# A Mamba scan block: the sum over state pairs is taken from GpSimd and put on VectorE

## The edit

GpSimd no longer clears `yac2` or adds to it; it only issues the store. VectorE writes the products of the first pair straight into the fp32 `yac2`, and for each of the seven other pairs it adds `tmpb` to `yac2` after its two multiplies. The waits of VectorE on GpSimd's semaphore `gv` go.

```diff
                                 vector.drain()
-                                if p >= 2:
-                                    vector.wait_ge(gv, gv_t(t - 1) + p - 1)
-                                elif t >= 1:
-                                    vector.wait_ge(gv,
-                                                   gv_t(t - 2) + NP - 1 + p)
+                                if p == 0:
+                                    for h in range(2):
+                                        vector.tensor_mul(
+                                            yac2[:, h * LOWN:
+                                                 (h + 1) * LOWN],
+                                            hb[:, h * L + LOWN:(h + 1) * L],
+                                            crg[gb % 2][
+                                                :, h * LOWN:(h + 1) * LOWN])
+                                    vector.drain().then_inc(ve, 1)
+                                    continue
                                 for h in range(2):
                                     vector.tensor_mul(
                                         tmpb[p % 2][:, h * LOWN:
...
                                             :, h * LOWN:(h + 1) * LOWN])
+                                vector.drain()
+                                vector.tensor_add(yac2[:, :], yac2[:, :],
+                                                  tmpb[p % 2][:, :])
                                 vector.drain().then_inc(ve, 1)
                             ldz.wait(vector, t)
-                            vector.wait_ge(gv, gv_t(t - 1) + NP)
...
                         for t in range(MT):
-                            if t >= 1:
-                                gpsimd.wait_ge(ve, ve_t(t - 1))
-                            gpsimd.memset(yac2[:, :], 0.0)
-                            gpsimd.drain()
-                            for p in range(NP):
-                                gpsimd.wait_ge(ve, ve_t(t - 1) + 1 + p + 1)
-                                gpsimd.tensor_add(yac2[:, :], yac2[:, :],
-                                                  tmpb[p % 2][:, :])
-                                gpsimd.drain().then_inc(gv, 1)
                             gpsimd.wait_ge(ve, ve_t(t))
                             ins = gpsimd.dma_start(
                                 out=y2_sp[t], in_=y2b[t % 2][:, :])
                             stt_.inc(ins, t)
-                            gpsimd.drain().then_inc(gv, 1)
                         stt_.wait_all(gpsimd, MT)
```

## What the kernel has to compute

```python
def step(h, inp):
    d_t, x_t, B_t, C_t = inp
    dA = jnp.exp(d_t[:, :, None] * negA[None])
    h = dA * h + (d_t * x_t)[:, :, None] * B_t[:, None, :]
    y_t = jnp.einsum('bdn,bn->bd', h, C_t)
    return (h, y_t)
...
y = y + x_ld * D[None, None, :]
y = y * _silu(z_bld)
```

## Where the time went without the edit

| | |
|---|---|
| time before, median of 2 runs | 10586.01 us (10547.74 to 10624.28) |
| the profiled execution's own time | 10552.75 us |
| its span, slowest core (core 7) | 10551.1 us |
| spans of the other cores | 10491.6 to 10535.8 us |
| VectorE busy, whole span | 7063.2 us (67%) |
| PE / ScalarE / GpSimd busy, whole span | 3158.2 / 2172.8 / 1795.0 us |
| VectorE busy in the 400 us from 7800 | 367.33 us |
| GpSimd / ScalarE busy in the same stretch | 94.28 / 107.27 us |

### Its profile

The page is one execution under the profiler, slowest core; times in us unless marked ns, Lnnn a source line. Parts: engine busy times, 40 slices in busy tenths (PEclk is TensorE's granted clock), DMA queues, the critical chain, the costliest instruction groups (busy, mean ns, idle before and its releaser), DMA issues. The chain is left out here.

```text
span 10551.1 us, 43229 instructions; the slowest of 8 cores (10491.6 to 10551.1 us)
## 1 busy us (share of the span) xinstructions
PE 3158.2 (30%) x11636; PEld 1217.7 (12%) x11636; DVE 7063.2 (67%) x3673; ACT 2172.8 (21%) x1565; POOL 1795.0 (17%) x1165
## 2 busy tenths in 40 slices
PE   0000000047795332222223322222322533233333
PEld 0000000023341111011101111111101211111111
DVE  0606144464420689888998889888898248887884
ACT  4040310322211222222222222222222000001000
POOL 0717101000001222222222222222222000000000
PEclk9999999998897666666666666666666766667777
DMA  8989678422243323333233333333332333445554
GB/s 288 319 304 317 245 258 260 166 70 72 72 159 118 125 106 125 114 115 118 107 114 112 114 115 111 121 115 115 116 115 105 111 104 128 151 151 191 190 187 165
DMA packets 403731, 1606.21 MB, mean 152 GB/s; under 512 B 45601, under 2 KB 94881, under 8 KB 356129
## 3 DMA queue, kind: packets, MB, share of 16 engines
q1 hardware_dynamic: 342434, 1376.89, 38.1%
q0 software_dynamic: 61056, 226.55, 5.5%
HBM read 1385.06 MB, written 218.10 MB: 152 GB/s over the span
## 5 line engine op out<-in xcount | busy, mean ns | idle before, releaser
L1189 DVE TENSOR_TENSOR_SCAN p_h<-p_da,p_u 128x4096 bf16<-128x4096 f32 x256 | 2225.2, 8692 | 20.5 <-issue 1.7
L1140 ACT ACTIVATE p_da<-p_e,nega 128x2048 f32<-128x2048 f32 x512 | 996.9, 1994 | 3331.5 <-DVEq L1205 3331.3
L1233 POOL TENSOR_TENSOR p_yac<-p_yac,p_tmp 128x2048 f32<-128x2048 f32 x256 | 1044.1, 4078 | 3327.5 <-DVEq L1205 3327.5
L1185 DVE TENSOR_TENSOR p_u<-p_p,p_brg 128x2048 bf16<-128x2048 bf16 x512 | 1456.6, 2884 | 94.9 <-DMA p_crg<-crep_sp 91.4
L1110 PE MATMUL p_psm<-p_tu,p_q1all 128*128 128x512 bf16 x2048 | 739.1, 540 | 1606.0 <-ACTq L1168 1606.0
L1110 PE MATMUL p_psm<-p_tg,p_q1all 128*128 128x512 bf16 x2048 | 585.7, 457 | 1683.0 <-DMA p_tg<-tern_g 1048.1
L686 PE MATMUL p_psin<-xnT,p_wb 128*128 128x512 bf16 x3072 | 738.9, 406 | 199.0 <-ACTq L711 180.2
L1411 PE MATMUL p_psd<-p_td,p_q3t 128*128 128x512 bf16 x2048 | 568.0, 411 | 310.0 <-DMA p_td<-tern_d 297.2
L1110 PEld LDWEIGHTS p_psm<-p_tu,p_q1all 128*128 128x128 bf16 x2048 | 256.7, 130 | 2088.4 <-issue 2037.4
L1110 PEld LDWEIGHTS p_psm<-p_tg,p_q1all 128*128 128x128 bf16 x2048 | 227.8, 113 | 2041.3 <-issue 1891.3
L253 DVE TENSOR_TENSOR pw_racc<-pw_racc,pw_rcol 128x1 f32<-128x1 f32 x96 | 15.3, 160 | 666.3 <-ACTq L245 666.3
(11 more groups left out here) (140 smaller groups left out, 4540.4 us busy)
## 6 DMA issues: line engine op xcount, KB each, us to landing
p_brg<-brep_sp SPq DMA_DIRECT2D x256, 1024.0 KB, 6.1
p_td<-tern_d SPq DMA_DIRECT2D x512, 512.0 KB, 5.4
pw_w<-w_gT SPq DMA_DIRECT2D x32, 4096.0 KB, 17.3
pw_w<-w_uT SPq DMA_DIRECT2D x32, 4096.0 KB, 17.0
pw_w<-w_dT SPq DMA_DIRECT2D x128, 1024.0 KB, 6.5
p_crg<-crep_sp SPq DMA_DIRECT2D x256, 512.0 KB, 7.2
p_wf<-w_in SPq DMA_DIRECT2D x64, 1024.0 KB, 5.8
tern_g<-pw_t POOLq DMA_DIRECT2D x256, 128.0 KB, 8.2
```

What stands on the lines that cost most here:

```text
L1140: scalar.activation(dab[p % 2][:, h * L:(h + 1) * L], ebuf[:, :], AF.Exp, scale=nega[:, t * DS + n: t * DS + n + 1])
L1185: vector.tensor_mul(ub[:, h * L:(h + 1) * L], pb[:, :], brg[gb % 2][:, h * L:(h + 1) * L])
L1189: vector.tensor_tensor_scan(hb[:, :], dab[p % 2][:, :], ub[:, :], 0.0, OP.mult, OP.add)
L1233: gpsimd.tensor_add(yac2[:, :], yac2[:, :], tmpb[p % 2][:, :])
```

## On the chip

Change in run time: -4.1%.

The kernel after the change takes 10155.71 us (median of 11 runs, 10101.1 to 10199.81), the kernel before 10580.28 us (median of 10 runs). The ratio is 0.959, with a 95% interval of 0.9559 to 0.9622: faster by 4.1%. The profiled execution of after took 10177.71 us; its slowest core is core 1, with a span of 10176.2 us.

What follows compares the result with a forecast made beforehand. VectorE was taken to bound the stage. Per tile, 31.1 us removed less 18.3 added gave 12.8, over 32 tiles about 410 us; from 10551 that gives about 10140, predicted as 10145 us, range 10070 to 10230.

Steps and rivals of the forecast that it cites:

- The sum: Over the stage: net 12.8 us saved per tile, 32 tiles, about 410 us off 10551.
- idle time before the D term: At each tile's end: VectorE's wait for GpSimd's last add, 4.39 us, goes.
- The stretch of the two B multiplies beside GpSimd's add: In seven pairs per tile: 3.82 us each is removed, 26.7 us per tile.
- The new add on VectorE: Seven adds of 2048 fp32 columns per tile: 2.44 us each from 2.29 plus drain, 17.1 us together.
- A drain of 0.15 us: After each new VectorE add: about 0.15 us on top of 2.29, giving 2.44 us.
- The first pair's C multiplies: In a tile's first pair: the two multiplies now write fp32 and may lose their speed, about 1.2 us more.
- The waits for loads at the start of a tile: At each tile's start: waits of 4.25 and 2.61 us stay, as they start from the tile's end.
- The rival: At the B multiplies: ScalarE's exponentials, 3.90 us, stretch them; time near 10995 us; slower by over 2% had chance 0.05.
- The step that was too narrow: At the B multiplies: the fast bf16 multiply cannot run while GpSimd adds, giving the 3.82 us stretch.

## Afterwards

### Why the prediction was right, and where its reason was too narrow

The main cause: GpSimd's add, which reads SBUF, and VectorE's multiplies, which have two inputs in SBUF, did not run at the same time, so the work "off" VectorE was on its path all along. Each of the two B multiplies of 2048 columns takes 1.22 us; with the 4.07 us add issued just ahead of them the pair took 6.18 us in place of 2.36. Taking the adds off GpSimd cut the B multiplies of the stage from 1456.6 to 604.2 us; putting adds of the same size back on GpSimd, on scratch data, brought them to 1455.2 us and the kernel from 10155.71 to 11120.09 us (one run).

**The sum.** The prediction said 10145 us, within 10070 to 10230; 10155.71 was measured. The forecast took 410 us off the stage. In the two profiled executions the stage became 409.0 to 439.9 us shorter on the eight cores, 429 in the mean, and VectorE's own rows give the upper end: B multiplies 604.2 - 1456.6 = -852.4, new adds +513.5, C multiplies (289.6 + 75.5) - 331.2 = +33.9, idle time before the D term 6.0 - 140.7 = -134.7, together -439.7 us. Where a core saved less, it waited longer for the loads at the start of its tiles: on core 5, which saved 409.0 us, these waits grew from 242.4 to 275.7 us, on core 7, which saved 439.9, from 251.7 to 253.2. That the kernel's time came within 11 us is in part luck: the forecast subtracted from the profiled span of 10551.1 us, 29 us under the median before of 10580.28, and its saving was too small, 410 us where the medians differ by 424.6; the two errors work against each other.

**Its terms.** The stretch of the two B multiplies beside GpSimd's add was put at 3.82 us for each of seven pairs of a tile, and all of it went. The new add on VectorE was estimated at 2.29 us from another two-input instruction with an fp32 input, and took 2.292. A drain of 0.15 us was added to each; the gap before the add is 0.08 us, and the gap between scan and C multiplies, where the wait on GpSimd had stood, shrank from about 0.15 to 0.08 us. Together a middle pair went from 16.67 to 15.15 us from one start of the B multiplies to the next, 1.52 us less where 1.38 was forecast. The first pair's C multiplies, which now write fp32, lost their speed as estimated: 2.36 in place of 1.29 us. The waits for loads at the start of a tile were forecast to stay, and did so nearly on most cores (4.25 and 2.61 us before, 4.21 and 2.74 after, in one tile each), but not on core 5. In VectorE's own work the forecast was thus low by 30 us in 440, in the small gaps, and longer load waits took some of this back on most cores; why those grew on core 5 was not tried.

**The rival.** That ScalarE's exponentials, which start in the same moment, stretch the multiplies was priced by the prediction at 10995 us. In the profile after they still start 0.16 us before the second pair's B multiplies and run 3.90 us, and the multiplies take 2.36 us. It was wrong.

**The step that was too narrow.** The prediction took it "that the fast bf16 multiply cannot run while GpSimd adds". The blocking is neither of the fast form nor of the multiply. In the kernel before with the input `pb` of the B multiplies in fp32, their slower form of 4.50 us per pair became 8.31 us beside the add, 3.81 us more, and the kernel took 11110.11 us (one run). In the kernel with the scratch adds the D term, 1284 ns alone, took 5138 ns with an add issued 0.02 us ahead of it. And with the kernel before changed so that GpSimd's adds start beside the scan, the scan kept its 8.69 us, the add behind it took 12.48 us, and the C multiplies behind the add 4.85 in place of 1.29 us: 10542.08 us, 0.4% under the kernel before. Had the narrow reason held, that kernel would have taken about 9,720 us (10577 less 7 x 3.82 x 32). Both reasons gave the same sum for this change, because it left GpSimd with no adds at all; they part as soon as one moves the adds.

**The reason in its wider form.** In the kernel after, two GpSimd memsets of a scratch tile at the moment of each old add, 3.6 us together, left the multiplies at 2.36 us and the kernel at 10135.21 us, ratio 0.9583 against the 0.959 of the change. So neither GpSimd's being busy nor its writes block; what the add does beyond the memset is read SBUF, and that is taken to be what blocks, though an add and a memset differ in their operation too. No GpSimd instruction that reads a single input was run beside a multiply, nor any VectorE instruction with one input beside the add; VectorE's one-column memset, with none, kept its 0.06 us when it started 0.04 us after the add.
The Trainium skill, "SBUF — State Buffer", section "Who interferes with whom", states it so: a VectorE instruction with two SBUF inputs contends with a GpSimd instruction that reads SBUF, not with one that only writes it, the ports that the two share are an exclusive lock, and the order of issue decides who blocks. This case's traces agree: stretches of 3.82 us (fast form), 3.81 (slow form) and 3.85 (D term), an add held behind a scan issued 0.06 us earlier (12.48 us), one held behind a multiply issued 0.17 us earlier (4.98 us), none with memsets.

**Why it pays at all.** Off VectorE's path GpSimd's slower add would be free. On it, the add cost VectorE 3.82 us for 4.07 us of GpSimd's work, and VectorE does the same in 2.29.
The Trainium skill, "GPSIMD Engine Reference", section "Elementwise — side-by-side cycle accounting", gives 4497 ns against 2293 ns for an fp32 add of N=2048; here GpSimd's add, with one bf16 input, took 4078 ns and VectorE's 2292.

**What the profiled spans hide.** The two spans differ by 374.9 us only. The slowest core after (core 1) began the stage at 3580.4 us, 75.0 us later than before. In the products ahead of it, from 2600 to 3200 us, the mean granted clock of TensorE, a mix of its levels of 2.4 and 1.2 GHz, was 0.76 of full speed against 0.89. What TensorE had done until then hardly tells the two apart: 9.22 us of work in the first 1600 us of either execution, then 336 us in the next 1000 against 323 before. Only core 0 shows the same, 0.77 and 79.8 us later; the six others had 0.88 or 0.89 there and began from 18.8 us earlier to 49.7 us later, so the clock is not all that moves the start: core 2 had 0.89 and began the 49.7 us later. Core 7 had 0.89 and its span was 459.6 us shorter than before. The code of those stages is the same in both kernels, so this is no effect that a trace ties to the change; why one core is granted less than another was not tried.

### What to carry to other kernels

Before work is given to GpSimd to unload VectorE, look at what VectorE runs beside it: beside the instructions with two SBUF inputs tried here (multiplies in both forms, the D term, the scan) an add on GpSimd took 3.6 to 3.9 us of its 4.07 from VectorE, at each of the moments tried, and then the 2.29 us add on VectorE beats the 4.07 us one on GpSimd. The sign in a profile is a group whose smallest and median durations are nearly equal while its largest is many times that (here 1210, 1224 and 5091 ns: of two multiplies only the first is stretched), beside an instruction of GpSimd that starts at the same moment. A memset, which only writes, cost VectorE nothing and can stay on GpSimd.

### What the runs showed of the hardware that was not expected

- A GpSimd add behind a scan waits the scan out: 12.48 us from start to end, for an add that takes 4.07 us where nothing held it. The busy time of GpSimd in the profile (2892.7 us for 256 adds in the kernel with the adds beside the scan, 1044.1 before) is then mostly waiting.
- The stretch is nearly equal, 3.81 to 3.85 us, for a VectorE instruction in the fast form, in the slow form, and for a three-operand one (the D term), and nearly the whole of the add's 4.07 us.
- Two multiplies of 1024 columns from bf16 inputs into an fp32 tile took 2.36 us where the same into bf16 took 1.29: the type of the output alone takes the speed away.
